# A two-layer graph kernel on one core: GpSimd's stores, fetches and gathers in another order, the variance's squares and two copies on ScalarE, the strip's maxima in fp16

**Profiler page.** The page is one execution under the profiler, slowest core; times in us unless marked ns, Lnnn a source line. Parts: engine busy times, 40 slices in busy tenths (PEclk is TensorE's granted clock), DMA queues, the critical chain, the costliest instruction groups (busy, mean ns, idle before and its releaser), DMA issues.

```text
span 821.5 us, 13129 instructions
## 1 busy us (share of the span) xinstructions
PE 692.8 (84%) x4470; PEld 247.3 (30%) x4470; DVE 672.2 (82%) x1007; ACT 575.0 (70%) x347; POOL 389.2 (47%) x281
## 2 busy tenths in 40 slices
PE   4995999999999999999999999999999999781000
PEld 1231333333333333333333333333333323240000
DVE  4583699999999999999999999999999997875120
ACT  3794878687878787878888787879697878551000
POOL 7000270708070616253443425261678587787674
PEclk9997999999999999999999999999999999895555
DMA  8985999999999999999999999999999999721422
GB/s 327 417 325 232 420 409 390 381 427 375 424 379 428 369 427 377 428 376 428 379 428 377 421 380 419 388 411 405 392 424 407 425 379 422 265 107 29 126 34 20
DMA packets 34543, 287.01 MB, mean 349 GB/s; under 512 B 7456, under 2 KB 13968, under 8 KB 18016
## 3 DMA queue, kind: packets, MB, share of 16 engines
q1 hardware_dynamic: 23168, 275.00, 81.1%
q0 software_dynamic: 9056, 9.73, 4.5%
q10 hardware_dynamic: 2304, 2.10, 0.7%
HBM read 279.46 MB, written 7.34 MB: 349 GB/s over the span
## 4 chain that ended last, share of the span: by engine, by line
issue 24%; DVE 23%; POOL 19%; DMA 10%; ACT 4%; PE 2%; DVEq 1%; POOLq 0%; SPq 0%; ACTq 0%
POOL gathered L453 10%; DVE work L718 7%; POOL cand L446 7%; DMA ring<-in_adj_t 6%; DVE work L707 6%; ACT work L538 4%; DMA agg_dram<-agg 3%; DVE work L714 2%; DVE work L724 2%; POOL out L493 1%; PE acc L1008 1%; DVE idx_cls L743 1%; DVE top_cls L739 1%; DVE work L727 1%; DMA work<-agg_dram,late_from 0%
## 5 line engine op out<-in xcount | busy, mean ns | idle before, releaser
L538 ACT CAST work<-ring 128x4096 f16<-128x4096 f32 x128 | 459.2, 3605 | 110.9 <-DVE work L718 56.6
L1008 PE MATMUL acc<-ring,x_pb 128*64 128x512 f32 x2048 | 458.6, 599 | 25.1 <-DMA ring<-in_adj_t 24.8
L446 POOL DMA_INDIRECT cand<-in_adj,cls_row x128 | 229.6, 1794 | 329.0 <-DVE cls_row L748 270.5
L1008 PEld LDWEIGHTS acc<-ring,x_pb 128*64 128x64 f32 x2048 | 140.7, 137 | 331.1 <-issue 277.4
L718 DVE TENSOR_TENSOR work<-work 128x4096 f16<-128x4096 f16 x96 | 219.9, 2291 | 21.7 <-ACT work L538 21.6
L707 DVE TENSOR_TENSOR work<-ring 128x2048 f32<-128x2048 f32 x90 | 211.1, 2359 | 14.6 <-DMA ring<-in_adj_t 13.5
L453 POOL DMA_INDIRECT gathered<-agg_dram,best x64 | 92.0, 1437 | 42.5 <-DMA agg_dram<-agg 24.5
L1026 PE MATMUL row_sums<-work,ones_cols 128*32 128x512 f32 x720 | 91.3, 604 | 5.5 <-DVE work L707 5.5
L1016 PE MATMUL row_sums<-ring,ones_cols 128*32 128x512 f32 x608 | 74.6, 629 | 13.7 <-DMA ring<-in_adj_t 13.7
L433 POOL TENSOR_TENSOR x_tq<-x_tq,b_row 128x256 f32 (+1 forms) x16 | 23.3, 1456 | 42.7 <-DMA x_tq<-in_x 42.4
L759 DVE MAX8 top_cand<-cand 128x8 f32<-128x128 f32 x64 | 13.9, 280 | 34.3 <-DMA cand<-in_adj,cls_row 34.3
(11 more groups left out here) (139 smaller groups left out, 480.8 us busy)
## 6 DMA issues: line engine op xcount, KB each, us to landing
ring<-in_adj_t SPq DMA_DIRECT2D x128, 2048.0 KB, 12.8
agg_dram<-agg POOLq DMA_DIRECT2D x20, 128.0 KB, 7.6
x_tq<-in_x SPq DMA_DIRECT2D x1, 2048.0 KB, 16.2
cand<-in_adj,cls_row POOLq DMA_INDIRECT x128
raw_dram<-feat_stage ACTq DMA_DIRECT2D x16, 128.0 KB, 9.3
out<-gathered SPq DMA_DIRECT2D x1, 1792.0 KB
x_pb<-in_x SPq DMA_DIRECT2D x1, 1536.0 KB, 14.5
gathered<-agg_dram,best POOLq DMA_INDIRECT x64, 6.0
```

The source lines that it names most:

```text
L446: pool.indirect_dma_start(out=cand[:, k, g * NB:(g + 1) * NB], out_offset=None, in_=classes, in_offset=bass.IndirectOffsetOnAxis(ap=cls_ro ...
L538: act.copy(half_chunk[c % 2], slot(c)).then_inc(half_done, 1)
L1008: last = pe.matmul(acc[0][at:at + D, :], x_pb[:, c * CB + b, :], slot(c)[:, b * W:(b + 1) * W], start=(c == 0 and b < 2), stop=(c == NC - ...
```

**Starting point.**

- median of 3 runs: 823.39 us (821.93 to 823.69)
- profiled execution, its own time: 823.35 us
- its span: 821.5 us
- PE busy: 692.8 us (84%)
- DVE busy: 672.2 us (82%)
- ACT busy: 575.0 us (70%)
- POOL busy: 389.2 us (47%)
- DMA: 287.01 MB, 349 GB/s over the span

**Reference program.**

```python
# x: (8192, 64); adj: (8192, 8192), sparse and random, values 0.05 to 1, diagonal set
h = maximum(layernorm(x), 0)
hid = tanh(concat([h, t], 1) @ W1 + b1)                  # W1: (65, 128)
XB = h @ B.T
x = x + hid @ W2 + b2 + adj @ XB - adj.sum(1, keepdims=True) * XB
h = maximum(layernorm(x), 0)
feats = (h @ W).reshape(-1, 8, 8)
scores = leaky_relu(a_self[:, :, None] + a_neigh[:, None, :], 0.2)
scores = scores + (-1e10 * (1 - adj))[None]
out = einsum('hij,jhd->ihd', softmax(scores), feats) + bias
x = x + relu(out)
```

**Modification.** GpSimd's program stores the aggregates of strip s - 1 ahead of the candidates' fetch of strip s, and the gather windows are counted in single transfers (14, 14, 14, 14 and 4) in place of whole strips (12, 16, 16, 12 and 4). In the last window four of the eight fetches stand ahead of the gathers and four behind. ScalarE squares the centred values and sums them by `accum_out`, in four instructions, in place of a multiplication and a reduction on VectorE, and copies the third-best class maximum and the two best candidates. The strip's maxima are written as fp16 and turned by a matmul with an fp16 identity. The diff, without declarations of semaphores and the places where only a counter or a name differs:

```diff
 SLOTS = 8
 SPAN = 8192
-WINDOWS = ((11, 0, 3), (12, 3, 7), (13, 7, 11), (14, 11, 14), (15, 14, 15))
+WINDOWS = ((11, 0, 14), (12, 14, 28), (13, 28, 42), (14, 42, 56), (15, 56, 60))
 EARLY = 14 * TB
 LATE = 15 * TB
...
         ones = sb("ones", [P, 1])
         node = sb("node", [P, NB], I32)
-        runmax = sb("runmax", [P, W])
+        runmax = sb("runmax", [P, W], F16)
+        ident16 = sb("ident16", [P, P], F16)
         top_cls = sb("top_cls", [P, TB, 8])
         idx_cls = sb("idx_cls", [P, TB, 8], U32)
...
                 pool.dma_start(agg_by_q[:, bass.ds(s, 1), :].rearrange("q a f -> q (a f)"), agg[:, :]).then_inc(agg_stored, 16)
-            def fetch_candidates(s):
-                pool.wait_ge(cls_row_done, s + 1)
-                pool.sem_inc(pool_past, 1)
-                for k in range(TB):
+            def fetch_rows(k0, k1):
+                for k in range(k0, k1):
                     for g in range(CLS):
                         pool.indirect_dma_start(
...
                         ).then_inc(cand_in, 16)
+            def fetch_candidates(s):
+                pool.wait_ge(cls_row_done, s + 1)
+                pool.sem_inc(pool_past, 1)
+                fetch_rows(0, TB)
+
             def gather(w, t0, t1):
+
+                pool.wait_ge(best_done, (t1 + TB - 1) // TB)
                 for t in range(t0, t1):
                     pool.indirect_dma_start(
...
             with pool.Fori(1, n0) as s:
                 add_b2(s + 1)
+                store_agg(s - 1)
                 fetch_candidates(s)
-                store_agg(s - 1)
-            for w, (known, s0, s1) in enumerate(WINDOWS):
+            for w, (known, t0, t1) in enumerate(WINDOWS):
                 if known + 1 < S:
                     add_b2(known + 1)
+                if w:
+                    pool.wait_ge(got[w - 1], 16 * (WINDOWS[w - 1][2] - WINDOWS[w - 1][1]))
+                store_agg(known - 1)
                 if known < S - 1:
                     fetch_candidates(known)
-                if w:
-                    pool.wait_ge(got[w - 1], 16 * TB * (WINDOWS[w - 1][2] - WINDOWS[w - 1][1]))
-                store_agg(known - 1)
+                else:
+                    pool.wait_ge(cls_row_done, S)
+                    fetch_rows(0, TB // 2)
                 pool.wait_ge(agg_stored, 16 * known)
-                pool.wait_ge(best_done, s1)
-                gather(w, s0 * TB, s1 * TB)
-            fetch_candidates(S - 1)
-
+                gather(w, t0, t1)
+            fetch_rows(TB // 2, TB)
             pool.wait_ge(agg_last_stored, 16)
...
                     in_offset=bass.IndirectOffsetOnAxis(ap=late_from[:, k:k + 1], axis=0),
                 ).then_inc(late_in, 16)
-            pool.wait_ge(best_done, S)
             gather(len(WINDOWS), LATE, LATE + 2)
             pool.wait_ge(late_in, 16 * SLOTS)
...
                 act.copy(acc_tq[:, :, :], ps_acc[:, :, 0:D + 1]).then_inc(acc_tq_done, 1)
+            def keep_third(s):
+                act.wait_ge(cls_top, s * TB + TB)
+                act.copy(third[:, bass.ds(s * TB, TB)], top_cls[:, :, CLS]).then_inc(third_kept, 1)
+
+            def keep_lead(s):
+                act.wait_ge(cand_top, s * TB + TB)
+                act.copy(lead[:, bass.ds(s * TB, TB), :], top_cand[:, :, 0:2]).then_inc(lead_kept, 1)
+
             def deviation_h1(s):
-                act.wait_ge(var_done, s + 1)
+                act.wait_ge(h1_centred, s + 1)
+                for k in range(TB):
+                    act.activation(tmp[:, k, :], cen[:, k, :], ACT.Square, accum_out=stat[:, 2, k:k + 1]).then_inc(var_done, 1)
+                act.wait_ge(var_done, s * TB + TB)
                 act.activation(stat[:, 3, :], stat[:, 2, :], ACT.Sqrt, bias=eps[:, :], scale=1.0 / D)\
                     .then_inc(std_done, 1)
...
                 strip_h(s)
                 halve(s, 4)
+                keep_third(s - 1)
+                if behind >= 2:
+                    keep_lead(s - 2)
                 halve(s, 5)
                 deviation_h1(s - 1)
...
             rectify(S - 2, False)
             keep_turned(S - 1)
+            keep_lead(S - 2)
+            keep_third(S - 1)
             deviation_h1(S - 1)
             keep_h1(S - 1, ps_hid)
             act.wait_ge(agg_last_ready, 1)
             keep_features(S - 1)
+            keep_lead(S - 1)
             act.wait_ge(flag_done, 1)
...
                 dve.wait_ge(dve_const, 5)
                 dve.tensor_copy(fold_rows[:, :], pstat[:, 0, 0:1].to_broadcast([P, D])).then_inc(dve_const, 1)
+                dve.tensor_copy(ident16[:, :], ident[:, :]).then_inc(dve_const, 1)
...
                     .then_inc(runmax_done, 1)
-            def search_classes(s):
+            def search_classes(s, first=False):
                 ts = bass.ds(s * TB, TB)
                 dve.wait_ge(runmax_turned, s + 1)
+                if not first:
+                    dve.wait_ge(third_kept, s)
                 dve.sem_inc(dve_past, 1)
                 for k in range(TB):
...
                     dve.max_index(idx_cls[:, k, :], top_cls[:, k, :], ps_turn[:, k * P:(k + 1) * P])\
                         .then_inc(cls_done, 1)
-                dve.tensor_copy(third[:, ts], top_cls[:, :, CLS]).then_inc(top_kept, 1)
                 dve.wait_ge(cls_done, s * TB + TB)
...
                     .then_inc(cls_step_done, 1)
-            def search_candidates(s):
+            def search_candidates(s, first=False):
                 ts = bass.ds(s * TB, TB)
                 dve.wait_ge(cand_in, s * (16 * TB * CLS) + 16 * TB * CLS)
+                if not first:
+                    dve.wait_ge(lead_kept, s)
                 dve.sem_inc(dve_past, 1)
                 for k in range(TB):
...
                 for k in range(TB):
                     dve.max_index(idx_cand[:, k, :], top_cand[:, k, :], cand[:, k, :]).then_inc(cand_done, 1)
-                dve.tensor_copy(lead[:, ts, :], top_cand[:, :, 0:2]).then_inc(top_kept, 1)
                 dve.wait_ge(cand_done, s * TB + TB)
...
                 x1 = x_tq[:, bass.ds(s * TB, TB), :]
-                c0 = s * 6
+                c0 = s * 4
                 dve.wait_ge(acc_tq_done, s + 1)
                 dve.tensor_tensor(tmp[:, :, :], ps_xb[:, :, :],
...
                 dve.tensor_scalar(stat[:, 1, :], stat[:, 0, :], -1.0 / D, None, ALU.mult).then_inc(chain, 1)
                 dve.wait_ge(chain, c0 + 4)
-                dve.tensor_tensor(cen[:, :, :], x1, wide(stat[:, 1, :], TB), ALU.add).then_inc(chain, 1)
-                dve.wait_ge(chain, c0 + 5)
-                dve.tensor_tensor(tmp[:, :, :], cen[:, :, :], cen[:, :, :], ALU.mult).then_inc(chain, 1)
-                dve.wait_ge(chain, c0 + 6)
-                dve.tensor_reduce(stat[:, 2, :], tmp[:, :, :], AX.X, ALU.add).then_inc(var_done, 1)
+                dve.tensor_tensor(cen[:, :, :], x1, wide(stat[:, 1, :], TB), ALU.add).then_inc(h1_centred, 1)
             def scale_h1(s):
...
                                   bias_row[:, :].unsqueeze(1).to_broadcast([P, TB, D]), ALU.add).then_inc(agg_pre_ready, 1)
-            def strip(s, first=False):
+            def strip(s, behind=3):
                 add_pair(s, 0)
...
                 dve.wait_ge(runmax_done, s)
                 fold_chunk(s, 1)
-                if not first:
+                if behind >= 2:
                     add_bias(s - 2)
-                    search_candidates(s - 2)
+                    search_candidates(s - 2, behind == 2)
                 fold_chunk(s, 2)
-                search_classes(s - 1)
+                search_classes(s - 1, behind == 1)
                 add_pair(s, 2)
                 fold_chunk(s, 3)
...
             fold_chunk(0, NC - 1)
             fold_maxima(0)
-            dve.sem_inc(pair_done, NPAIR)
-            strip(1, first=True)
-            with dve.Fori(2, S) as s:
+            strip(1, behind=1)
+            strip(2, behind=2)
+            with dve.Fori(3, S) as s:
                 strip(s)
             add_bias(S - 2)
...
                 pe.wait_ge(runmax_done, s + 1)
                 for k in range(TB):
-                    last = pe.transpose(ps_turn[:, k * P:(k + 1) * P], runmax[:, k * P:(k + 1) * P], ident[:, :])
+                    last = pe.matmul(ps_turn[:, k * P:(k + 1) * P], runmax[:, k * P:(k + 1) * P], ident16[:, :],
+                                     start=True, stop=True)
                 last.then_inc(runmax_turned, 1)
```

More of the change, by code:

```diff
@@ L209, in build @@
         x1_done = sem("x1_done")
+        h1_centred = sem("h1_centred")
         var_done = sem("var_done")
@@ L230, in build @@
         cand_done = sem("cand_done")
-        top_kept = sem("top_kept")
+        third_kept = sem("third_kept")
+        lead_kept = sem("lead_kept")
         best_done = sem("best_done")
@@ L835, in strip @@
                 fold_maxima(s)
+            dve.sem_inc(pair_done, NPAIR)
             for g in range(NC + 1):
@@ L862, in _ @@
             dve.wait_ge(pool_const, 16)
```

(13 more changed lines are left out.)

**Predicted.** The prediction took VectorE, with the ring's transfers, to bound the strips and GpSimd's queue to set the end from 590 us. It subtracted 26 us from 823.4 to get 797 us, range 788 to 805; the strips' 4 us were not added.

**After the run.** New time over old: 0.9633, so faster.

The changed kernel takes 792.95 us (median of four runs, 791.81 to 793.58) against 823.30 us of the kernel before, measured beside it: a ratio of 0.9633, 95% interval 0.9616 to 0.9649, 30.4 us faster. The profiled execution's span went from 821.5 to 791.5 us.

The account below looks back on a forecast made before the run.

Parts of the forecast that it names:

- The queue's term: GpSimd's queue, which sets the end from 590 us: reordering store and fetches ends it 26 us sooner.
- the strips: VectorE's work in each strip: 0.3 us less a strip, 4 us over fourteen strips, partly inside the 26.
- about 23 of the 24.5 us of waits for the store go: GpSimd's queue: with the store issued first, eight fetches (17.6 us under load) cover its landing.
- a window costs close to one strip, 17.6 + 26 + 1 us: GpSimd's queue: fetches and gathers of a window nearly keep pace with a strip of 43 us.
- The count of 128 fetches and gathers: GpSimd's queue from 590 us: store waits stand in series with 128 fetches and gathers.
- the first scatter comes at 769 us instead of 795.35: GpSimd's queue after the loop: last full fetch starts near 703, late gathers end at 766, scatters from 769.
- VectorE's waits of 7.1 and 10.9 us for candidates go: VectorE waiting on GpSimd's fetched candidates: both waits vanish as the queue nearly keeps pace.
- the squares: Centring in each strip: VectorE loses 0.92 us; ScalarE's four squares, some 0.3 us each, precede the 1.28 us table load.
- The copy of the leading value: VectorE in each strip: the 0.15 us copy precedes a 1 us wait for ScalarE, so removing it gives nothing.
- The copy of the third value: VectorE in each strip: one of two copies removed, 0.15 us each.
- the maxima: VectorE in each strip: half of the 0.69 us maxima is saved.
- The way to slower: ScalarE's handover to the folds: squares and table load add 3 us in 15 strips, 45 us, giving 842; slower 0.03.

**Why the time fell inside the range although the sum was wrong.**

The forecast was 797 us, within 788 to 805, and the kernel took 792.95. The queue's term was too large by some 15 us, a term of some 12 us for the counters was missing, and the strips, named at 4 us but not added, gave about 6. These nearly cancelled, so the close hit is luck.

- **The gain has three parts, and one as large as the largest was not in the sum.** Put back one at a time, the two counters cost 11.7 us, GpSimd's program 10.6 and VectorE's work 6.3, together 28.6 of the 30.4 us. The counters are the missing part: the loads of strip 1 waited for a counter that VectorE first set after the prologue. With its start moved ahead, and that of its partner on TensorE, the first load went out at 47.7 us and not 69.3, and the fifth pair addition of strip 1 came 13.2 us earlier. With these two moves put back alone the kernel took 804.69 us; made alone in the old kernel they took it from 822.64 to 811.05. The prediction has no term for them.
- **That about 23 of the 24.5 us of waits for the store go, and 26 us in all with a fetch that starts sooner.** The waits did go, all 24.5. The step that failed is the net of the exchange: the store itself waits for the previous window's gathers to land, and with the store moved ahead of the fetches nothing covers that wait any longer. It grew from 1.7 to 14.5 us. GpSimd's chain from strip 11's first fetch to the first scatter became 11.4 us shorter, and with its old program put back alone the kernel took 803.55 us, 10.6 us more. With only the order of fetches and store put back it took 805.49; with only the old window sizes put back 792.72, no change.
- **That a window costs close to one strip, 17.6 + 26 + 1 us.** It took 47.6 to 49.3 us from store to store, longer than a strip of 42.4, so the queue did not keep pace; the landing waits of 2.8 to 5.3 us are most of what the sum left out. The count of 128 fetches and gathers in this queue is too high as well: the trace of the kernel before has 40 fetches, 62 gathers and 8 late gathers from 572 us to the first scatter. The sum does not use it.
- **That the first scatter comes at 769 us instead of 795.35.** It came at 765.50, but 18.4 of these 29.9 us were there before GpSimd's chain began: the head start of strip 1 and the strips.
- **That VectorE's waits of 7.1 and 10.9 us for candidates go.** The first went; of the second, behind the loop, 4.9 us stayed (at 715.76 us), which GpSimd's chain did not wait for.
- **That the strips give 0.3 us each, 4 us.** They gave 0.53 us (42.95 to 42.42), and with that work put back the kernel took 799.22 us, 6.3 us more. The mechanism held for the squares: four of them take 1.07 us with their accumulator reads (307.50 to 308.57), the table load of 1.28 us follows them instead of passing in a wait, and VectorE waits 0.54 us for the root. So of 0.92 us taken from VectorE there, 0.29 are left. The copy of the leading value gave nothing, as forecast: the fold behind it still waits 0.99 us for ScalarE (0.98 before). The copy of the third value, for which 0.15 us were counted, gave nothing either, and the maxima gave 0.13 us. Another 0.11 us a strip stay gained with both copies back on VectorE, and their cause is open. The table load of 1.28 us agrees with about 1,283 ns that the Trainium skill states in "ScalarE: Activation LUTs", section "What ACT_TABLE_LOAD costs"; the drain of some 1,380 ns that it adds for a switch does not show here, where the load begins 0.01 us behind the last accumulator read and the root 0.02 us behind the load.
- **The way to slower, a handover from ScalarE that costs each strip 3 us more,** did not come about: the wait for the root is 0.54 us a strip, less than VectorE's saving.

**What to carry to other kernels.**

Read a moved counter as an instruction: ask which queue waits for it and where it stood until then; here two of them were worth as much (11.6 and 11.7 us) as the whole reordering (10.6 and 12.5 us). Where a transfer is moved ahead in a queue, list the waits that move with it: covering one landing may uncover another, and the gain is the difference. When a sum of parts hits the total, put each part back alone before believing the split.

**What was not expected of the hardware.**

GpSimd's indirect DMAs come in two lengths. GpSimd's and VectorE's timelines of the changed kernel, first inside a strip beside additions and maxima, then inside it beside searches, then after the last fold:

```profile
570.44 2.28 DVE L744 TENSOR_TENSOR work<-work 128x4096 f16<-128x4096 f16 x1
571.65 1.89 POOL L461 DMA_INDIRECT gathered<-agg_dram,best  x1 [0.30 <-issue]
572.64 2.28 DVE L733 TENSOR_TENSOR work<-ring 128x2048 f32<-128x2048 f32 x1
573.85 1.89 POOL L461 DMA_INDIRECT gathered<-agg_dram,best  x1 [0.30 <-issue]
...
587.65 0.95 POOL L461 DMA_INDIRECT gathered<-agg_dram,best  x1 [0.30 <-issue]
...
588.12 0.29 DVE L792 FIND_INDEX8 idx_cand<-top_cand,cand 128x8 uint32<-128x128 f32 x1
...
588.91 0.95 POOL L461 DMA_INDIRECT gathered<-agg_dram,best  x1 [0.30 <-issue]
...
718.39 0.89 DVE L767 MAX8 top_cls<-ps_turn 128x8 f32<-128x128 f32 x4
...
719.19 0.95 POOL L461 DMA_INDIRECT gathered<-agg_dram,best  x1 [0.30 <-issue]
```

While VectorE runs additions and maxima of two tiles one after another, one gather takes 1.89 us and starts 2.2 us after the last, once per VectorE instruction; beside searches it takes 0.95 us and the next starts 1.25 us later, inside a strip as well as behind the loop. This fits the Trainium skill, "SBUF — State Buffer", section "Who interferes with whom", by which an instruction of VectorE with two inputs in SBUF contends with a GpSimd instruction that reads SBUF. The same section reports a probe in which `tensor_tensor` did not stall DMA, and infers that this is because the making of descriptors needs the write interface, of which `tensor_tensor` takes none; in this trace indirect DMAs, which read their offsets from SBUF, do take twice the time beside it.

Behind the last strip ScalarE's copy of the turned sums starts at 736.11 us, 21.6 us after the matmul that it waits for has ended (714.52):

```profile
736.11 0.38 ACT L604 COPY acc_tq<-ps_acc 128x260 f32<-128x260 f32 x1 [24.80 <-remote]
```

In the three other runs with the new order ScalarE also sits idle ahead of this copy, for 19.6 to 23.1 us. GpSimd's chain sets the end and did not wait for it. What holds the copy is open; it was not tried.
